# Expert outputs of a mixture-of-experts stage stored by an indirect DMA that skips empty slots

**Profiler page.** The page is one execution under the profiler, slowest core; times in us unless marked ns, Lnnn a source line. Parts: engine busy times, 40 slices in busy tenths (PEclk is TensorE's granted clock), DMA queues, the critical chain, the costliest instruction groups (busy, mean ns, idle before and its releaser), DMA issues. The chain is left out here.

```text
span 2963.0 us, 36885 instructions; the slowest of 8 cores (2886.9 to 2963.0 us)
## 1 busy us (share of the span) xinstructions
PE 2022.5 (68%) x13758; PEld 1191.0 (40%) x13821; DVE 2296.6 (78%) x3086; ACT 1749.6 (59%) x2253; POOL 888.4 (30%) x739
## 2 busy tenths in 40 slices
PE   2526766897795556676746676774666676488889
PEld 2313333443343344454534454543544444133333
DVE  4447855777588778888969897896988886588777
ACT  3746831223335577787868787885888776143332
POOL 0014411112105423333314344341334330444423
PEclk8757778999997878888878887887878887699999
DMA  7581179988947988989989989999799997966543
GB/s 193 210 204 25 29 199 135 126 148 121 126 96 148 204 189 198 201 212 194 198 216 195 195 203 186 221 194 214 194 191 196 191 200 181 313 177 198 171 146 113
DMA packets 173177, 522.23 MB, mean 176 GB/s; under 512 B 39508, under 2 KB 44244, under 8 KB 154038
## 3 DMA queue, kind: packets, MB, share of 16 engines
q0 software_dynamic: 80384, 335.29, 61.8%
q1 hardware_dynamic: 82822, 166.76, 17.1%
q10 hardware_dynamic: 9792, 17.83, 1.7%
HBM read 727.06 MB, written 144.97 MB: 294 GB/s over the span
## 5 line engine op out<-in xcount | busy, mean ns | idle before, releaser
L1101 PE MATMUL sco<-ar 128*128 128x0 bf16 (+1 forms) x4096 | 582.5, 306 | 211.4 <-DMA ar<-egu_w 155.0
L1101 PEld LDWEIGHTS sco<-ar 128*128 128x128 bf16 x4096 | 442.5, 110 | 312.4 <-issue 151.1
L734 POOL DMA_INDIRECT ar<-xn_own_d,ar x256 | 471.5, 1842 | 103.4 <-issue 62.4
L1116 PE MATMUL pb<-ar 128*128 128x0 bf16 (+1 forms) x2048 | 343.0, 301 | 57.7 <-ACT ar L1184 34.2
L839 DVE TENSOR_TENSOR ar<-ar 128x1024 f32<-128x1024 f32 x256 | 308.0, 1203 | 81.6 <-ACT ar L773 78.1
L781 ACT ACTIVATE ar<-ar,s_expA 128x1024 f32<-128x1024 f32 x256 | 281.6, 1142 | 106.9 <-DMA ar<-L_d 78.6
L1184 ACT CAST ar<-pb 128x512 bf16<-128x512 f32 x512 | 281.9, 599 | 96.6 <-PE pb L1116 96.0
L856 DVE TENSOR_TENSOR ar<-ar 128x1024 f32<-128x1024 f32 x256 | 311.5, 1217 | 0.5
L864 DVE TENSOR_TENSOR ar<-ar 128x1024 f32<-128x1024 f32 x256 | 311.8, 1218 | 0.0
L765 PE MATMUL pb<-ar,s_sel 96*128 96x512 bf16 x256 | 110.2, 430 | 294.2 <-ACT ar L773 272.0
L852 DVE TENSOR_TENSOR_SCAN ar<-ar,s_cry 128x1024 f32<-128x1024 f32 x128 | 300.0, 2344 | 0.2
(11 more groups left out here) (220 smaller groups left out, 3130.3 us busy)
## 6 DMA issues: line engine op xcount, KB each, us to landing
ar<-egu_w POOLq DMA_DIRECT2D x58, 2048.0 KB
out_all<-ar SPq DMA_DIRECT2D x256, 256.0 KB
ar<-edown_w POOLq DMA_DIRECT2D x58, 1024.0 KB, 13.2
ar<-sgu_w POOLq DMA_DIRECT2D x32, 512.0 KB, 12.2
egu_bf<-egu_w POOLq DMA_DIRECT2D x48, 256.0 KB, 15.0
ar<-egu_bf POOLq DMA_DIRECT2D x6, 2048.0 KB
ar<-tw_bf ACTq DMA_DIRECT2D x36, 256.0 KB
tw_bf<-tail_w POOLq DMA_DIRECT2D x33, 256.0 KB, 16.0
```

What stands on the lines that cost most here:

```text
L734: g.indirect_dma_start(s_braw[ex % 2][:, sb, :], None, xn_own_d, IndirectOffsetOnAxis(s_gtT[:, gc:gc + 1], 0), bounds_check=last, oob_is_e ...
L1101: mm = t.matmul(out, s_wg[ex % 2][:, h, m * 512 + ic * 128:m * 512 + (ic + 1) * 128], rows, start=(h == 0), stop=(h == 7))
L1116: mm = t.matmul(out, s_eact[e % 2][:, i, ic * 128:(ic + 1) * 128], cols, start=(i == 0), stop=(i == 3))
```

**Starting point.**

| what | value |
|---|---|
| time, median of 3 | 2987.54 us (2987.19 to 2991.88) |
| profiled execution, its own time | 2964.83 us |
| its span, core 1 (slowest) | 2963.0 us |
| shortest core | core 2, 2886.9 us |
| PE, DVE, ACT, POOL busy | 68%, 78%, 59%, 30% of the span |
| DMA, whole span | 522.23 MB, mean 176 GB/s |

**Task.**

```python
xn = _layernorm(x)                      # x: (8, 2048, 1024)
x  = x + attn(xn, ...) + ffn(xn, ...)

# in attn: s6, a scan over time with 16 states for each of 1024 channels
def step(h, inp):
    dt_t, B_t, C_t, u_t = inp
    dA = jnp.exp(dt_t[..., None] * A)
    h = dA * h + (dt_t * u_t)[..., None] * B_t[:, None, :]
    y = jnp.einsum('bdn,bn->bd', h, C_t)
    return (h, y)

# in ffn: TOP_K = 8, CAPACITY = 512, E = 64, H = 1024, I = 512
pos  = jnp.take_along_axis(jnp.cumsum(onehot, axis=0) - 1, e_flat[:, None], axis=1)[:, 0]
slot = jnp.minimum(pos, CAPACITY)
buf  = jnp.zeros((E, CAPACITY + 1, H), x.dtype).at[e_flat, slot].set(x[tok])
gu_e = jnp.einsum('ech,ehf->ecf', buf, expert_gate_up_w)
act  = _silu(gu_e[..., :I]) * gu_e[..., I:]
out_e = jnp.einsum('eci,eih->ech', act, expert_down_w)
y = out_e[e_flat, slot] * w_flat[:, None]
y = jnp.where((pos < CAPACITY)[:, None], y, jnp.zeros_like(y))
```

**Patch.** The outputs of the experts are stored by an indirect DMA of GpSimd with an index for each slot: the slot's own row for a slot with a token, a row past the bound for an empty one, which the DMA leaves out. The indices (`s_stT`) are made once, by three more operations of DVE beside the gather's table. There are six output buffers for four; the two more take the room of the scan's state tile, since the scan now writes its state over its decay tile, and the decay waits for a later event. GpSimd's order for each expert becomes the gate-up load of the next expert, the gathers of the one after it, the down load, with a store after each unit. SyncE is left with the scan's loads, one after the other.

```diff
-    out_all = dram_t("out_all", (E * CAP, D), BF16)
+    out_all = dram_t("out_all", (E * CAP, D // 2), U32)
...
-    s_hh = A.f32(1024)
+    s_eout = [A.bf(1024) for _ in range(2)]
...
-    NEO = 4
+    NEO = 6
...
+        def load_wd(g, ex):
+            if ex >= 2:
+                g.wait_ge(S("ed_pe"), 8 * (ex - 1))
+            src = din["edown_w"][ex]
+            if ex in PRE:
+                src = edown_bf[PRE.index(ex) * 128:(PRE.index(ex) + 1) * 128, :].rearrange("p (c f) -> p c f", c=4)
+            g.dma_start(out=s_wd[ex % 2], in_=src).then_inc(S(f"wd_in{ex % 2}"), 16)
...
@@ decay (ACT)
             if r >= 4:
-                a.wait_ge(S("scan_h"), r - 3)
+                a.wait_ge(S("scan_hy"), r - 3)
+                last = scan_step(r - 4)
+                if last[1] == 0:
+                    a.wait_ge(S("scan_cry"), 64 * (last[0] // 2) + (r - 4) % 64 + 1)
@@ scan (DVE)
-            v.tensor_tensor_scan(s_hh, s_dA[st % 4], s_X[st % 2], init, OP.mult, OP.add).then_inc(S("scan_h"), 1)
+            h = s_dA[st % 4]
+            v.tensor_tensor_scan(h, s_dA[st % 4], s_X[st % 2], init, OP.mult, OP.add).then_inc(S("scan_h"), 1)
...
@@ SyncE
-            load_at = {}
             for ph in range(1, 4):
                 for g in range(4):
-                    load_at.setdefault(unit_of[64 * ph - 4 + g] - 5, []).append((ph, g))
-            for q in range(NU):
-                s.wait_ge(S("eo_act"), 2 * (q + 1))
-                s.dma_start(out=out_all[q * 128:(q + 1) * 128, :], in_=s_eout[q % NEO]).then_inc(S(f"eo_out{q % NEO}"), 16)
-                for ph, g in load_at.get(q, []):
                     load_uL(s, ph, g)
@@ GpSimd
-            for ex in range(E):
-                if ex + 1 < E:
-                    gather(g, last, ex + 1)
-                if ex:
-                    load_wg(g, ex)
-                if ex >= 2:
-                    g.wait_ge(S("ed_pe"), 8 * (ex - 1))
-                src = din["edown_w"][ex]
-                if ex in PRE:
-                    src = edown_bf[PRE.index(ex) * 128:(PRE.index(ex) + 1) * 128, :].rearrange("p (c f) -> p c f", c=4)
-                g.dma_start(out=s_wd[ex % 2], in_=src).then_inc(S(f"wd_in{ex % 2}"), 16)
+            gather(g, last, 1)
+            lasts = g.to_reg(E * CAP - 1)
+            for r in range(NU + 5):
+                ex, ic = divmod(r, 4)
+                if ic == 0 and ex < E:
+                    if ex + 1 < E:
+                        load_wg(g, ex + 1)
+                    if ex + 2 < E:
+                        gather(g, last, ex + 2)
+                    load_wd(g, ex)
+                if r >= 5:
+                    q = r - 5
+                    g.wait_ge(S("eo_act"), 2 * (q + 1))
+                    g.indirect_dma_start(out_all, IndirectOffsetOnAxis(s_stT[:, q:q + 1], 0), s_eout[q % NEO].bitcast(U32), None,
+                                         bounds_check=lasts, oob_is_err=False).then_inc(S(f"eo_out{q % NEO}"), 16)
@@ the table's end (DVE)
-                    v.tensor_scalar(s_gtT, pb[6][:, 0:256], float(L), None, OP.add).then_inc(S("route_dve"), 1)
+                    v.tensor_scalar(s_gtT, pb[6][:, 0:256], float(L), None, OP.add)
+                    v.tensor_scalar(s_row[:, 0:256], s_iotc, 128.0, s_tokv[:, 0:1], OP.mult, OP.add).then_inc(chain, 1)
+                    v.tensor_scalar(s_row[:, 256:512], pb[6][:, 0:256], 0.0, DROP + L, OP.is_ge, OP.mult).then_inc(chain, 1)
+                    n += 2
+                    v.wait_ge(chain, n)
+                    v.scalar_tensor_tensor(s_stT[:, :], s_row[:, 256:512], float(L), s_row[:, 0:256],
+                                           OP.add, OP.add).then_inc(S("route_dve"), 1)
```

More of the change, by code:

```diff
@@ L228, in build_program @@
     s_sg = small("s_sg", (128, NO))
-    s_cnt = small("s_cnt", (128, 8 * E), U32)
+    s_cnt = small("s_cnt", (128, 4 * E), U32)
+    s_stT = small("s_stT", (128, 4 * E), U32)
     s_rs = small("s_rs", (128, 2 * NO))
@@ L588, in build_program @@
     s_pf = s_rep
+    s_row = Region(ar, EB + 21504, 512).f32(512)
     s_vw = Region(ar, EB + 8192, 4096).bf(8, D)
@@ L603, in build_program @@
     s_eact = [Region(ar, EB + q, 1024).bf(4, 512) for q in (18432, 19456)]
-    s_eout = [Region(ar, EB + q, 512).bf(1024) for q in (20480, 20992, 21504, 23040)]
+    s_eout += [Region(ar, EB + q, 512).bf(1024) for q in (20480, 20992, 21504, 23040)]
     s_es1 = [Region(ar, EB + q, 512).f32(512) for q in (22016, 22528)]
     s_gtT = Region(ar, EB + 25600, 256).u32(256)
-    NEO = 4
+    NEO = 6
     NU = 4 * E
@@ L855, in scan @@
             v.wait_ge(S("scan_h"), st + 1)
-            v.tensor_tensor(s_X[st % 2], s_hh, s_bC[st // 4 % 2], OP.mult).then_inc(S("scan_hy"), 1)
+            v.tensor_tensor(s_X[st % 2], h, s_bC[st // 4 % 2], OP.mult).then_inc(S("scan_hy"), 1)
             if c2 == 0:
-                v.tensor_copy(s_cry[:, col:col + 1], s_hh[:, 1023:1024]).then_inc(S("scan_cry"), 1)
+                v.tensor_copy(s_cry[:, col:col + 1], h[:, 1023:1024]).then_inc(S("scan_cry"), 1)
             else:
@@ L883, in _ @@
             store_dn(s, NO - 1)
-            load_at = {}
             for ph in range(1, 4):
                 for g in range(4):
-                    load_at.setdefault(unit_of[64 * ph - 4 + g] - 5, []).append((ph, g))
-            for q in range(NU):
-                s.wait_ge(S("eo_act"), 2 * (q + 1))
-                s.dma_start(out=out_all[q * 128:(q + 1) * 128, :], in_=s_eout[q % NEO]).then_inc(S(f"eo_out{q % NEO}"), 16)
-                for ph, g in load_at.get(q, []):
                     load_uL(s, ph, g)
-            for p in range(NEO):
-                s.wait_ge(S(f"eo_out{p}"), 16 * len(range(p, NU, NEO)))
             for p in range(2):
@@ L971, in _ @@
             g.wait_ge(S("zero_pool"), 4)
-            for ex in range(E):
-                if ex + 1 < E:
-                    gather(g, last, ex + 1)
-                if ex:
-                    load_wg(g, ex)
-                if ex >= 2:
-                    g.wait_ge(S("ed_pe"), 8 * (ex - 1))
-                src = din["edown_w"][ex]
-                if ex in PRE:
-                    src = edown_bf[PRE.index(ex) * 128:(PRE.index(ex) + 1) * 128, :].rearrange("p (c f) -> p c f", c=4)
-                g.dma_start(out=s_wd[ex % 2], in_=src).then_inc(S(f"wd_in{ex % 2}"), 16)
+            gather(g, last, 1)
[13 more added lines that the diff above has]
+                                         bounds_check=lasts, oob_is_err=False).then_inc(S(f"eo_out{q % NEO}"), 16)
+            for p in range(NEO):
+                g.wait_ge(S(f"eo_out{p}"), 16 * len(range(p, NU, NEO)))
             g.wait_ge(S("wcast"), 16 * NTW)
@@ L1079, in counts @@
             def counts(ex):
-                t.reg_load(regs, s_cnt[0:1, 8 * ex:8 * ex + 4])
+                t.reg_load(regs, s_cnt[0:1, 4 * ex:4 * ex + 4])
                 rest = [(one, one)] * 3
@@ L1240, in _ @@
                     v.wait_ge(chain, n)
-                    cnt8 = s_cnt.rearrange("p (e f) -> p e f", f=8)
+                    cnt8 = s_cnt.rearrange("p (e f) -> p e f", f=4)
                     v.tensor_scalar(cnt8[:, :, 0], s_sc[0], 16.0, None, OP.max).then_inc(chain, 1)
@@ L1525, in _ @@
                 m = 8 * ib + j
-                p.indirect_dma_start(s_crow[n % NCR], None, out_all, IndirectOffsetOnAxis(s_gx[:, m:m + 1], 0),
+                p.indirect_dma_start(s_crow[n % NCR].bitcast(U32), None, out_all, IndirectOffsetOnAxis(s_gx[:, m:m + 1], 0),
                                      bounds_check=last, oob_is_err=False).then_inc(S(f"crow_in{n // 4 % 2}"), 16)
```

**After the run.** The edit saved 3.8% of the run time.

The changed kernel takes 2875.35 us (median of 4, 2874.36 to 2880.3), against 2989.71 us before (median of 4, 2987.19 to 3027.88). The ratio is 0.9624, with a 95% interval of 0.9605 to 0.9642: faster by 3.8%, some 112 us. One of the four executions before (3027.88 us) ran in a slower state of the chip, and the ratio and the 112 us go by the other three, median 2987.54 us. The profiled execution took 2874.36 us. Its slowest core is core 7; core 1, whose rows were shown of before, is 5 us shorter and is read here.

What follows compares the result with a forecast made beforehand. The prediction took the expert stage to be bound by weight transfers, with DVE's scan some 15% below. About 50 us of gate-up waits and some 20 us at phase changes took 2987.5 to 2917 us, range 2855 to 2980.

Steps and rivals of the forecast that it cites:

- What bounds the stage: Expert stage, core 1: bound by weight transfers, DMA engines busy 0.95 of the time, DVE's scan some 15% below.
- The wait for gate-up weights: Expert stage: gate-up load issued 8 us earlier; about 50 of 73 us of DVE wait come back.
- The phase changes of the scan: Scan's phase changes: SyncE issues the scan's loads once their buffers are free; some 20 us come back.
- Fewer transfers: Stores of empty slots dropped: 100 of about 200 us of DMA time goes on core 1, nearly all on most others.
- same time: In the sum: the gain from fewer transfers is mostly that already counted in gate-up and phase-change waits.
- The added stores: GpSimd: 256 indirect stores added at 1.8 us, some 470 us; room, as it is busy 142.24 of 400 us.
- The way to the other side: GpSimd's order: stores waiting for evictions hold the next weight load 1 us an expert; 3050 us; slower given 0.14.

**Why the prediction was right in direction and range and short in size.**

The forecast was 2917 us in a range of 2855 to 2980, and 2875.35 us were measured. The outcome, faster by 3.8% or 112 us, has one main cause: the rows of empty slots that are no longer written. Cores 0 and 1 gain by their own, and so do cores 2 to 7. With all else changed but every row stored, the kernel took 2953.6 us, 1.1% under the kernel before, against 2875.4 us, 3.8% under it, with the skipping: 79 us. The rest, 33 us, is what the gate-up load moved ahead in GpSimd's order gave by itself on the kernel before.

- **What bounds the stage.** The forecast named the weight transfers, and DVE some 15% below. Right. Before, the DMA engines were busy for 0.95 of 1400 to 1800 us on core 1 and DVE for 342.29 of 400 us; after, DVE is busy for 363.25 us there, with the DMA engines still at 0.94, and for 365 to 385 us on cores 2 to 7, with the DMA engines at 0.78 to 0.86. So DVE is now nearly the whole pace of the stage on those cores. The stage shrank by 105 us on core 1, and its DVE idle time by about 100 us. (1558 us for 64 experts are 24.3 us each, not the 24.5 of the forecast; nothing in its sum hangs on it.)
- **The wait for gate-up weights.** The forecast gave back 50 of 73 us of DVE's wait behind them, by fewer transfers and an earlier load together. DVE's idle time at the gated product fell by 46 us (94.7 to 48.6), so the size was right; but in the profiled executions all of it came with the skipping. With the new order and all rows stored, TensorE's wait for gate-up weights was gone (155.0 to 1.6 us), and DVE still idled 94.3 us there. At a DMA share of 0.97 the wait had gone elsewhere: idle time before an expert's first down matmuls rose from 21.9 to 103.5 us, most of it put down to the down weights by inference, and the gate-up matmuls waited for ACT's gathered rows 102.2 us instead of 37.6. With the old order and rows skipped, core 7 still waited 63.4 us for gate-up weights at a DMA share of 0.81; that part was lateness.
- **The phase changes of the scan.** Forecast 20 us, by SyncE's freed loads. DVE's idle time at a phase's start fell by 21 us (51.0 to 29.7), and putting the loads back at their old places cost some 15 us (ratio 0.9675 for 0.9624). Right in size, but not by the loads alone: with all rows stored and the loads free the idle time was 38.5 us, so 9 of the 21 us came with the skipping; 3 came with the order alone, and 9 with the freed loads, the six buffers and GpSimd's stores together.
- **Fewer transfers.** Here is the step that failed. The forecast worked out 100 us of DMA time for core 1 and then booked it as "mostly the same time" as the waits above, adding nothing, so that the sum stopped at 70 us. The runs give the skipping 79 us with the new order (0.9889 to 0.9624) and 68 us with the old (1 to 0.9774, the free scan loads and buffers among it); the order gives 33 us alone (0.9888) and 45 us beside the skipping, each to some 16 us or more. Within that the two add up in the kernel's time. For the rows that the forecast counted its "same time" was right. What it left out is a third row, the scan's input product waiting for ACT's spread rows, 75.2 us before and 42.1 after: 33 us came back there, most of the 42 us by which the forecast fell short, and 18 of the 33 with the skipping (59.8 us with all rows stored). Why this row follows the weights is read from the program and not tried: ACT works through its list in order, and where it waits for an expert's matmuls it stands ahead of the spread rows. Nor does the DMA time set the gain by itself. Against the kernel that stores all rows, the skipping took 129 us off GpSimd's queue on core 1 (69.9% of 2936.3 us to 67.1% of 2867.2) and the core's span fell by 69 us; on core 7 it took 222 us (67.9% of 2924.1 us to 61.4% of 2872.6), and the span fell by 52 us, with DVE busy for 0.96 of the time by then.
- **The added stores.** Forecast 470 us of GpSimd at 1.8 us each, with room for it. Measured 449.2 us at 1755 ns on core 1, GpSimd still waiting 354 us for evictions. Storing all rows this way, with six buffers and the scan's loads free, took the same ratio as storing them from SyncE under the same order (0.9889 and 0.9888). The Trainium skill, "DMA: Bandwidth & Descriptors", section "Issuing engines are not separate DMA queues", says that DMAs started by ScalarE, SyncE or GpSimd run on the same 16 DMA engines and interleave with each other. That pair of runs agrees with it as far as a package of three differences can: who issued the stores made no difference clear of the intervals, how many rows they moved did.
- **The way to the other side,** 3050 us by stores that hold up weight loads in GpSimd's one order, did not happen. What it feared can be seen on a small scale. In the timeline of GpSimd after, core 1, a gate-up load (L729) goes out right behind a store (L991), and so does the next, 26 us later:
```profile
1601.71 0.98 POOL L991 DMA_INDIRECT out_all<-ar,s_stT  x1 [1.45 <-ACT ar L1196]
1602.88 0.57 POOL L729 DMA_DIRECT2D ar<-egu_w  x1 [0.19 <-issue]
1603.73 2.84 POOL L744 DMA_INDIRECT ar<-xn_own_d,ar  x1 [0.27 <-issue]
...
1611.90 0.60 POOL L737 DMA_DIRECT2D ar<-edown_w  x1
...
1626.94 1.74 POOL L991 DMA_INDIRECT out_all<-ar,s_stT  x1 [6.64 <-issue]
1628.66 0.62 POOL L729 DMA_DIRECT2D ar<-egu_w  x1
```
The down load follows the gate-up load by 9 us, behind the four gathers. Whatever the stores take of GpSimd's time, TensorE has no wait for gate-up weights on this core or on core 7.

What stays open: the six buffers were not tried by themselves, nor was the state written over the decay tile. ACT waited for that tile's later event 38.4 us on core 1, all of it ahead of the expert stage; for the earlier event it had waited 26.9 us in the kernel before. Nor was one core of a neighbouring pair made to skip without the other, so that a limit which two neighbours share is not ruled out.

**What to carry to other kernels.**

When the DMA engines are full (0.95 to 0.97 of this stage), a load moved ahead hands most of its wait on, here to the load that is now last and to an eviction that it had covered: 155 us of waiting gone from one line gave 33 us of time, and 45 us once the transfers had shrunk. Bytes that nobody reads are worth leaving out on the core that writes them, even if a slower-looking path with an index for each row has to do it; the gain ends where the next engine is full. In the sum, count every wait of the bounding engine in the stage (here DVE's 220.9 us in three rows), not only those that name the late transfer.

**What the runs showed of the hardware.**

- An indirect store whose rows are mostly out of bounds was no cheaper to issue. On core 1 it took 1.53 us (median; 0.98 to 3.66 us) with about half of its rows written and 1.53 us with all of them; on core 7 1.85 us with next to none written and 1.69 us with all. Core 7 after:
```profile
L991 POOL DMA_INDIRECT out_all<-ar,s_stT x256: 983/1848/3657, 1036.2 to 2425.8; - x128
```
- DMA share and bandwidth don't fall alike. On core 1 the bandwidth fell from 203 to 190 GB/s and the share only from 0.95 to 0.94. The bytes that went were the cheap ones: before, SyncE's and ACT's queue moved 166.76 MB in 17.1% of the engines' time and GpSimd's, mostly weights, 335.29 MB in 61.8%, 1.8 times as long for a byte.
- With skipping on cores 2 to 7 alone, core 1 was 3 us faster than with all rows stored (2933.2 for 2936.3 us): the stores of those six cores were no cost to core 1 that shows. Core 0 stored all of its rows in both, so this says nothing of two neighbours.
